# Column tiles of TensorE for the score blocks and the third application of a segmented attention kernel

### What is the reference?

```python
def step(carry, seg):
    mem, z = carry
    qq, kk, vv = seg
    sigma_q = jax.nn.elu(qq) + 1.0
    scores = jnp.einsum('bhsk,bhtk->bhst', qq, kk) / scale
    if CAUSAL:
        scores = jnp.where(causal_mask, scores, -jnp.inf)
    att_dot = jax.nn.softmax(scores, axis=-1) @ vv
    att_mem = sigma_q @ mem / (sigma_q @ z)
    sigma_k = jax.nn.elu(kk) + 1.0
    ...
    delta = vv - sigma_k @ mem / (sigma_k @ z)
    mem_new = mem + jnp.einsum('bhsk,bhsv->bhkv', sigma_k, delta)
    z_new = z + sigma_k.sum(axis=-2, keepdims=True).transpose(0, 1, 3, 2)
    att = beta * att_mem + (1.0 - beta) * att_dot
    out = att.reshape(Bsz, SEG, H * DV) @ Wo
    return ((mem_new, z_new), out)
```

### What does the change do?

The scores become eight 64x64 products for each head. The two halves of the output partitions (`lo` 0 and 1) get different blocks: the stationary operand has 64 columns and the output stands in 64 partitions of the bank. The mask product is made of two such halves too. The probabilities are then half as wide, and one transpose turns two of them; the blocks land in a `prob_t` that is zeroed once, by two copies for each head. The third application writes its two batches to different halves of the partitions in place of accumulating both with zero blocks between. Queries are stored in the order of the keys. In even steps both heads' scores now stand ahead of the sixth projection (`fill(5)`). There is also a small reordering of the set-up.

```diff
@@ -88,7 +88,7 @@
         looked_f = looked[:, :].bitcast(fp32)
         ident = sb("ident", [P, P])
         ident_b = sb("ident_b", [P, P], bf16)
-        mask_b = sb("mask_b", [P, P], bf16)
+        mask_b = sb("mask_b", [P, SEG], bf16)
         z_first = sb("z_first", [P, V1])
         small = sb("small", [P, 40])
         spare, eps_t = small[:, 0:7], small[:, 7:8]
...
@@ -108,7 +108,7 @@
         idx_now = sb("idx_now", [P, LW], i32, attn)
         hit = sb("hit", [P, 2, LW], fp32, attn)
         w_acc = sb("w_acc", [P, LW], fp32, attn)
-        prob = sb("prob", [P, HU, TPB, P], fp32, attn)
+        prob = sb("prob", [P, HU, TPB, SEG], fp32, attn)
 
 
         sig_k = sb("sig_k", [P, HU, KS], fp32, attn)
...
@@ -358,12 +354,12 @@
                                             base=0, pattern=[[-1, P]], channel_multiplier=1))
             in_turn(nc.gpsimd.tensor_copy(ident_b[:, :], ident[:, :]))
 
-            in_turn(nc.gpsimd.memset(mask_b[:, :], NEG))
-            for lo, col in ((0, SEG), (SEG, 0)):
-                part = mask_b[lo:lo + SEG, col:col + SEG]
-                in_turn(nc.gpsimd.memset(part, 0.0))
+            in_turn(nc.gpsimd.memset(mask_b[:, :], 0.0))
+            for lo in (0, SEG):
+                part = mask_b[lo:lo + SEG, :]
                 in_turn(nc.gpsimd.affine_select(out=part, in_=part, compare_op=ALU.is_ge, fill=NEG, base=0,
                                                 pattern=[[-1, SEG]], channel_multiplier=1))
+            in_turn(nc.gpsimd.memset(prob_t[:, :, :, :], 0.0))
 
             nc.gpsimd.memset(looked[:, :], -1).then_inc(pads_set, 1)
 
...
@@ -533,8 +529,7 @@
                 if i < 2:
                     copy(k_raw[:, h, :], src)
                 else:
-                    nc.scalar.activation(swapped(q_raw[:, h, :]), src.rearrange("p (k two s) -> p k two s", two=2, s=SEG),
-                                         ACT.Copy, scale=SCALE)
+                    nc.scalar.activation(q_raw[:, h, :], src, ACT.Copy, scale=SCALE)
                 if not (first and i < 2):
                     act.wait_ge(sig_done, 4 * w + i - 1)
 
...
@@ -554,7 +549,7 @@
             def softmax_exp(w, h):
                 act.wait_ge(max_done, 2 * w + h + 1)
                 for k in range(TPB):
-                    done = nc.scalar.activation(prob[:, h, k, :], sx[h][:, k * P:(k + 1) * P], ACT.Exp,
+                    done = nc.scalar.activation(prob[:, h, k, :], sx[h][:, k * SEG:(k + 1) * SEG], ACT.Exp,
                                                 bias=s_negmax[:, h, k:k + 1])
                 done.then_inc(prob_done, 1)
 
...
@@ -604,7 +599,11 @@
 
                 def pt(h):
                     act.wait_ge(pt_done, 2 * u + h + 1)
-                    copy(prob_t[:, h], tr[h][:, :].rearrange("p (k s) -> p k s", s=P)).then_inc(pt_out, 1)
+                    for lo in range(2):
+                        rows = slice(lo * SEG, (lo + 1) * SEG)
+                        halves = prob_t[rows, h].rearrange("p (k e) (c s) -> p k (e c) s", e=2, c=2)
+                        copy(halves[:, :, 2:0:-1] if lo else halves[:, :, 0:4:3],
+                             tr[h][rows, 0:2 * P].rearrange("p (k c s) -> p k c s", c=2, s=SEG)).then_inc(pt_out, 1)
 
                 def attT(h):
                     act.wait_ge(attT_done, 2 * u + h + 1)
...
@@ -619,7 +618,8 @@
                         else:
                             act.wait_ge(rden_done, 6 * u + 2 * (seg - 1) + h + 1)
                         rows = slice((1 - b) * SEG, (2 - b) * SEG)
-                        nc.scalar.activation(att_mem[rows, h, seg - 1, :], cb[h][rows, b * V1:b * V1 + DK],
+                        to = rows if seg == 1 else slice(b * SEG, (b + 1) * SEG)
+                        nc.scalar.activation(att_mem[to, h, seg - 1, :], cb[h][rows, b * V1:b * V1 + DK],
                                              ACT.Copy, scale=r_den[rows, h, b:b + 1])\
                             .then_inc(am_read if b else am_half, 1)
 
...
@@ -835,7 +833,7 @@
             def softmax_max(w, h):
 
                 dve.wait_ge(s_done, 2 * w + h + 1)
-                nc.vector.reduce_max(s_negmax[:, h, :], sx[h][:, :].rearrange("p (k t) -> p k t", t=P), AX.X,
+                nc.vector.reduce_max(s_negmax[:, h, :], sx[h][:, 0:TPB * SEG].rearrange("p (k t) -> p k t", t=SEG), AX.X,
                                      negate=True).then_inc(max_done, 1)
 
 
...
@@ -1076,11 +1076,15 @@
 
                 pe.wait_ge(proj_out, 6 * w + 2 + h + 1)
                 out_ = sx[h]
-                mm(out_[:, :].rearrange("p (k t) -> p k t", t=P), ident_b[:, :],
-                   mask_b[:, :].unsqueeze(1).to_broadcast((P, TPB, P)), start=True, stop=False)
+                for lo in range(2):
+                    mm(out_[lo * SEG:(lo + 1) * SEG, 0:TPB * SEG].rearrange("p (k t) -> p k t", t=SEG),
+                       ident_b[:, lo * SEG:(lo + 1) * SEG], mask_b[:, :].unsqueeze(1).to_broadcast((P, TPB, SEG)),
+                       start=True, stop=False)
                 for k in range(TPB):
-                    done = mm(out_[:, k * P:(k + 1) * P], q_raw[:, h, k * P:(k + 1) * P],
-                              k_raw[:, h, k * P:(k + 1) * P], start=False, stop=k == TPB - 1)
+                    for lo in range(2):
+                        at = (2 * (k - k % 2) + 2 * (lo ^ (k % 2)) + k % 2) * SEG
+                        done = mm(out_[lo * SEG:(lo + 1) * SEG, k * SEG:(k + 1) * SEG], q_raw[:, h, at:at + SEG],
+                                  k_raw[:, h, at:at + SEG], start=False, stop=k == TPB - 1)
                 done.then_inc(s_done, 1)
 
             def wo(n, part, out_):
...
@@ -1212,8 +1216,9 @@
                                           mem[:, h, b, :], start=True, stop=True)
                         else:
                             for a in range(2):
-                                done = mm(cb[h][:, 0:V1], sig[:, par, h, (4 + 6 * a) * SEG:(6 + 6 * a) * SEG],
-                                          mem[:, h, 1 - a, :], start=a == 0, stop=a == 1)
+                                block = 4 + 7 * a
+                                done = mm(cb[h][a * SEG:(a + 1) * SEG, 0:V1], sig[:, par, h, block * SEG:(block + 1) * SEG],
+                                          mem[:, h, 1 - a, :], start=True, stop=True)
                         done.then_inc(app_done, 1)
 
                 def pt(h):
...
@@ -1222,13 +1227,14 @@
                     else:
                         pe.wait_ge(skn_out, 2 * u + 2)
                     pe.wait_ge(prob_done, 2 * u + h + 1)
-                    for k in range(TPB):
-                        done = nc.tensor.transpose(tr[h][:, k * P:(k + 1) * P], prob[:, h, k, :], ident[:, :])
+                    for k in range(0, TPB, 2):
+                        done = nc.tensor.transpose(tr[h][:, k * SEG:(k + 2) * SEG],
+                                                   prob[:, h, k:k + 2, :].rearrange("p k s -> p (k s)"), ident[:, :])
                     done.then_inc(pt_done, 1)
 
                 def pv(h, b):
                     i = 2 * h + b
-                    pe.wait_ge(pt_out, 2 * u + h + 1)
+                    pe.wait_ge(pt_out, 2 * (2 * u + h + 1))
                     if b == 0:
                         if h == 0:
                             pe.wait_ge(prob_done, 2 * u + 2)
...
@@ -1254,7 +1260,8 @@
                     pe.wait_ge(att_done, 2 * u + h + 1)
                     pe.wait_ge(app_read, 6 + 6 * u + 4 + h + 1)
                     for k in range(TPB):
-                        done = nc.tensor.transpose(tr[h][:, :].rearrange("p (r b s a) -> p s b a r", b=BPB, s=TPB, a=NA)[:, k],
+                        rows = tr[h][:, :].rearrange("p (r b s a) -> p s b a r", b=BPB, s=TPB, a=NA)[:, k]
+                        done = nc.tensor.transpose(rows if k % 2 else rows[:, ::-1],
                                                    att[:, h, k, :], ident[:, :])
                     done.then_inc(attT_done, 1)
 
...
@@ -1297,10 +1304,12 @@
                 wo_part(1)
                 pv(1, 1)
                 apply(3)
-                fill(5)
                 if with_wo:
                     score(0)
-                score(1)
+                    score(1)
+                fill(5)
+                if not with_wo:
+                    score(1)
                 if not front:
                     pe.wait_ge(ft_out, NFT_GU)
                     gate_up(0, 0, (1,))
```

More of the change, by code:

```diff
@@ L209, in build @@
         NFT = NFT_GU + NC * NJ // 4
-        def swapped(t):
-            return t.rearrange("p (k two s) -> p k two s", two=2, s=SEG)[:, :, ::-1, :]
         def runs(t, tb, h):
@@ L686, in _ @@
                     split_hi(0, V_)
-                if i == 2:
+                if i == 3:
                     first_rstd(2)
@@ L803, in _ @@
             refine(1)
-            normalise(1)
-            aggregate(2)
             def betas_ready(n):
@@ L953, in step @@
                 pv(1, 1)
-                with_wo = t % 2 == 0
```

(9 more changed lines are left out.)

### Where does the old version spend its time?

One profiled execution on the slowest core, in us unless ns is written; L12 is line 12 of the kernel. 1 busy time (PEld: TensorE's weight loads), 2 busy tenths in 40 slices (PEclk: granted clock), 3 DMA queues, 4 the chain that ended last, 5 costly groups with the idle time before them and its releaser, 6 DMA issues.

```text
span 894.6 us, 19543 instructions
## 1 busy us (share of the span) xinstructions
PE 866.6 (97%) x6140; PEld 792.0 (89%) x6140; DVE 617.6 (69%) x1670; ACT 516.1 (58%) x1285; POOL 669.4 (75%) x603
## 2 busy tenths in 40 slices
PE   7999999999999999999999999999999999999997
PEld 4888988898989898998889888989898988899997
DVE  8787776878587877777677867786777766743322
ACT  5866665656565656665666646565656466633332
POOL 4999979876996879787978698769968799523323
PEclk9999999999999999999999999999999999999999
DMA  7400010000000010001000100001000000000112
GB/s 237 137 1 1 8 61 2 0 6 29 31 1 6 0 61 1 0 6 60 1 0 6 60 1 0 6 16 45 1 6 0 25 1 1 14 25 24 36 47 59
DMA packets 20986, 22.93 MB, mean 26 GB/s; under 512 B 1888, under 2 KB 18624, under 8 KB 20928
## 3 DMA queue, kind: packets, MB, share of 16 engines
q1 hardware_dynamic: 20928, 22.33, 8.0%
HBM read 15.76 MB, written 2.11 MB: 20 GB/s over the span
## 4 chain that ended last, share of the span: by engine, by line
PE 75%; DVE 13%; issue 5%; POOL 3%; ACT 2%; DVEq 0%; DMA 0%; POOLq 0%; ACTq 0%
PE pj L1028 9%; PE pj L1030 9%; PE pj L1029 9%; PE cb L1199 7%; PE cb L1211 6%; PE sx L1082 4%; PE sx L1029 4%; PE sx L1030 4%; PE sx L1028 4%; PE tr L1257 3%; PE sx L1239 3%; PE tr L1226 2%; DVE mem L874 2%; DVE att L911 2%; PE tr L1239 2%
## 5 line engine op out<-in xcount | busy, mean ns | idle before, releaser
L381 POOL TENSOR_SCALAR hit<-idx_now,small 128x544 f32<-128x544 int32 x128 | 281.1, 2196 | 9.5
L387 POOL TENSOR_TENSOR w_acc<-w_acc,hit 128x272 f32<-128x272 f32 x256 | 201.2, 807 | 13.2
L622 ACT ACTIVATE att_mem<-cb,small 64x128 f32<-64x128 f32 x256 | 92.7, 362 | 51.8 <-DVE small L882 45.6
L1028 PE MATMUL pj<-xT_hi,w_hi 128*128 128x512 f32 x254 | 111.0, 437 | 0.1
L889 DVE SCALAR_TENSOR_TENSOR delta<-cb,small,vb 64x128 f32<-64x128 f32 x256 | 89.7, 350 | 17.6 <-ACT att_mem L622 3.7
L1030 PE MATMUL pj<-xT_hi,w_lo 128*128 128x512 f32 x254 | 100.5, 396 | 0.0
L1029 PE MATMUL pj<-xT_lo,w_hi 128*128 128x512 f32 x254 | 99.9, 393 | 0.0
L557 ACT ACTIVATE prob<-sx,small 128x128 f32<-128x128 f32 x256 | 74.1, 391 | 39.3 <-DVE small L838 39.3
L487 ACT ACTIVATE v<-pj 128x512 f32<-128x512 f32 x64 | 37.6, 588 | 95.5 <-PE pj L1030 95.4
L480 POOL TENSOR_TENSOR hT_lo<-h_f,hT_hi 128x512 fp32r<-128x512 f32 x24 | 32.4, 1357 | 78.3 <-ACT hT_hi L487 78.3
L874 DVE TENSOR_TENSOR mem<-cb,mem 128x258 f32<-128x258 f32 x128 | 54.3, 425 | 48.5 <-PE cb L1199 46.5
(11 more groups left out here) (155 smaller groups left out, 2489.0 us busy)
## 6 DMA issues: line engine op xcount, KB each, us to landing
idx_now<-looked SPq DMA_DIRECT2D x8, 272.0 KB, 2.4
looked<-w_acc SPq DMA_DIRECT2D x8, 272.0 KB, 2.4
xn<-in_L_attn_x SPq DMA_DIRECT2D x4, 512.0 KB, 6.9
w_raw<-in_L_attn_Wk SPq DMA_DIRECT2D x8, 256.0 KB, 2.9
w_raw<-in_L_attn_Wq SPq DMA_DIRECT2D x8, 256.0 KB, 3.4
w_raw<-in_L_attn_Wv SPq DMA_DIRECT2D x8, 256.0 KB, 3.7
xn<-in_L_attn_Wo SPq DMA_DIRECT2D x1, 2048.0 KB, 8.2
x_in<-in_L_attn_x SPq DMA_DIRECT2D x16, 128.0 KB, 2.6
```

What stands on the lines that cost most here:

```text
L381: nc.gpsimd.tensor_scalar(hit[:, k % 2, :], idx_now[:, :], float(k), lut_bc[:, k:k + 1], ALU.is_equal, ALU.mult).then_inc(hit_done, 1)
L387: done = nc.gpsimd.tensor_tensor(w_acc[:, cols], w_acc[:, cols], hit[:, k % 2, cols], ALU.add)
L622: nc.scalar.activation(att_mem[rows, h, seg - 1, :], cb[h][rows, b * V1:b * V1 + DK], ACT.Copy, scale=r_den[rows, h, b:b + 1])\
L1028: mm(out_, a_hi, b_hi, start=first, stop=False)
```

### How fast was the old version?

| | |
|---|---|
| median of 3 runs | 896.88 us (896.6 to 897.53) |
| the profiled execution | 896.43 us, span 894.6 us |
| TensorE busy in the span (matmuls) | 866.6 us, 97% |
| TensorE weight loads | 792.0 us, 89% |
| VectorE / ScalarE / GpSimd busy | 617.6 / 516.1 / 669.4 us |
| share of TensorE in the chain that ended last | 75% |
| share of VectorE in that chain | 13% |

### Faster or slower?

Faster: a run takes 2.3% less time than it did.

The changed kernel takes 876.11 us (median of four runs, 875.49 to 877.85) where the kernel before took 896.74 us beside it: a ratio of 0.977 (95% interval 0.976 to 0.978), 20.6 us less. The prediction was 864 us.

The account below looks back on a forecast made before the run. TensorE was taken to bound the loop. Savings of 14 us (transposes), 7 (odd steps' scores) and 23 (even steps) make 44, against 10 for tile changes: 897 - 44 + 10 = 863, taken as 864 us, range 842 to 891.

Parts of the forecast that it names:

- TensorE bounds the loop, and less work there counts: Loop: TensorE busy 805 of 824 us; what shortens its stream counts one for one, until a step waits for VectorE.
- The column tiles overlap, and a head's scores save 0.45 us of 0.88: Score products of each head: two column tiles overlap, saving about 0.45 us of 0.88, though not all reaches the end.
- The third application saves 0.35 us in even steps and nothing in odd ones: Third application: overlap saves 0.35 us of 0.88, which counts in 16 even steps; in odd steps it becomes wait.
- The halved transposes of the probabilities save 14 us in full: Probability transposes: four fewer of 0.11 us in each of 32 steps, 14 us; called the surest term.
- In odd steps head 0's scores still count, 7 us, and the transposes with them: Odd steps: head 0's scores count, 16 x 0.45 = 7 us; halved transposes count in every step.
- In every step one way into column tiles and one way out count, 0.165 us each, 10 us: Entering and leaving column tiles: each drain up to 0.165 us, two counting in each of 32 steps, 10 us against the gain.
- The scores ahead of the sixth projection give 0.2 us in an even step: Even steps: scores moved ahead of the sixth projection save an estimated 0.2 us a step, part of 16 x 1.45 = 23 us.
- The split copy of the transposed probabilities lies off the path: ScalarE's copies of the transposed probabilities: two in place of one, off the path, with no time counted.

### Why was the prediction right in its direction and too hopeful in its size?

The main cause of the gain is that two column tiles of TensorE work at once, in a loop that TensorE bounds. Done one tile after the other, with the very same instructions, the score products made the kernel 15.8 us slower again, of a gain of 20.6. The loop has 32 steps; the even ones but the first hold the output projection, the odd ones don't. The prediction had 33 us. Of the 12 that are missing, about 7 are from the odd steps (0.56 us a step by the prediction's terms, 0.11 measured, times 16) and about 4.5 from the even ones (1.56 and 1.28).

- **TensorE bounds the loop, and less work there counts.** Right in even steps, and in odd ones up to the third update of the memory. Its busy time fell by 37.5 us and the span by 20.9; the other 16.6 are new waits. The attention transpose waits for VectorE's attention sum for 13.6 us where it was 5.2, and the applications for VectorE's memory addition for 10.8 us where it was 4.8.
- **The column tiles overlap, and a head's scores save 0.45 us of 0.88.** Right. Sixteen score instructions follow at 0.027 us where eight followed at 0.11: with its masks a head takes 0.58 us beside its neighbour in even steps, where it took 1.12.
- **The third application saves 0.35 us in even steps and nothing in odd ones.** Right. Put back to full width it cost 6.2 us; the even steps grew by 0.40 us and the odd ones by next to nothing.
- **The halved transposes of the probabilities save 14 us in full.** Too high. Done twice they cost 9.2 us, and an even step grew by 0.13 or 0.25 us where 0.44 was forecast; that is most of what even steps miss. In the step whose rows were read, head 1's count in full, while of head 0's about half ends in a wait, as the application behind them can't start before VectorE has made the memory addition.
- **In odd steps head 0's scores still count, 7 us, and the transposes with them.** This is the step that failed. With transposes and switching the prediction expected 0.56 us of each odd step, 9 us; the odd steps gave 0.11, 1.7 us in 15 (0.26 in 14 of them, and a loss in one). The gain was there at the third update, 0.5 us in both kinds of odd step. The third step of a pair of heads kept it to its end (21.02 to 20.54 us). The first lost it on the way to the attention transpose (18.01 to 17.88): from the third update to there it took 5.6 us before and 5.9 after, with VectorE at work without a gap in the changed kernel. And in the last pair of heads one odd step grew by 1.9 us: TensorE waited 2.64 us at the first update where it had waited 1.27, until just behind the end of GpSimd's product of the first values, and then ran at a granted clock of 0.50 for a short stretch.
- **In every step one way into column tiles and one way out count, 0.165 us each, 10 us.** The size of a pair was near: 0.17 us more on the way out and 0.10 on the way in, 0.27 together, against 0.33. The count was right for even steps, where everything in tiles stands in one row. With the scores behind the sixth projection again in even steps, which adds one more pair, the kernel lost 5.3 us. An odd step has three pairs (head 0's scores, the third application, head 1's scores), of which only the first lies ahead of the third update.
- **The scores ahead of the sixth projection give 0.2 us in an even step.** Near: 0.28, and the pair of changes that the order saves, 0.27 us, accounts for it.
- **The split copy of the transposed probabilities lies off the path.** It takes 0.77 us of ScalarE a head where the one copy took 0.60. The traces agree: in neither kernel does TensorE sit idle ahead of the products that read it.

The single costs don't add up to the gain: the four edits put back took 15.8, 9.2, 6.2 and 5.3 us, 36.5 together, of 20.6. That two pieces can end in the same wait, and that each edit moves VectorE against GpSimd, would explain it; no run puts two of them back together.

Not settled is how much of the odd steps' loss is VectorE's queue by itself and how much is its meeting with GpSimd. With the attention sum cut to one column the wait before the attention transpose went from 13.6 to 5.3 us and the odd steps became 0.4 to 0.5 us shorter, but a later step grew by 0.73 us, and the whole kernel gained 1.3 us only; its profiled execution also lost 4.9 us in one step of the first pair, behind a longer wait and at a lower granted clock. The same edit made to the kernel before gave 4.8 us. So the queue accounts for 2.6 us of the difference in the 14 odd steps ahead of the last pair. Nor did any run change GpSimd's work, so what is said of the last pair of heads is read from the traces and not shown.

### What carries over to other kernels?

- Two products of 64 output rows are worth putting into two column tiles when they stand next to each other in program order, alternating: the same sixteen instructions took 0.63 us alternating and 0.92 us one tile after the other.
- Put all work in tiles into one row. Each extra way out and in cost 0.27 us of TensorE's time, and one more in every second step made this kernel 5.3 us slower (4.2 us in those steps themselves).
- When the bound engine is busy 97% of the time, look step by step at what stands second. A share over the whole loop hid that in every second step TensorE already waited 0.23 to 0.38 us for VectorE at the attention transpose, and that work saved just ahead of such a wait is worth nothing.
- Look at the last steps of a loop as well. One step in which TensorE waited 1.4 us longer and then ran at a granted clock of 0.50 took back 1.9 us of a gain of 20.6.

### What did the runs show of the hardware?

**Two column tiles overlap fully even at 64 columns.** Instructions of the two tiles started 3 to 7 ns apart, and the next pair about 0.055 us later, when they alternated. Sixteen fp32 instructions of 64 columns follow at 0.027 us on average, half of the 0.053 us at which the application's 129 columns went in tiles and a quarter of the 0.11 us of the full array. One tile after the other, they followed at 0.058 us, but for three that ran beside the other tile's last. "TensorEngine Tiling (Array Packing)" of the Trainium skill, under Theoretical Speedup, gives up to 2x for a dimension of at most 64; the application, whose moving columns did not change, went from 0.11 to 0.053, so the trace agrees.

**A change between the full array and column tiles costs time.** It was 0.17 us on the way out (a projection product 0.22 us behind the last application product, where these follow each other at 0.053) and 0.10 on the way in (the mask product 0.21 us behind the projection's, in place of 0.11). The same page, under Key Properties, says that a change of the tiling mode drains TensorE; the rows agree that there is a gap at both ends.

**TensorE's granted clock can be lower behind a wait.** In the changed kernel TensorE sat idle for 2.64 us at one first update, and the granted clock was 0.50 (1.2 GHz) in the stretch behind it, from 701.8 to 705.2: four instructions took 2.06 us where they took 1.11 at a clock of 1.00, behind a wait of 1.27 us in the kernel before. A wait of 2.35 us at the same place, in the run with the even steps' scores behind the sixth projection, left the clock at 1.00, so the length of the wait alone doesn't tell.

**VectorE and GpSimd lengthen each other's instructions.** One and the same VectorE instruction (L823, two inputs, 256 columns) took 0.41 us in the changed kernel and 0.98 us in the run with the attention sum cut to one column, where an addition of GpSimd had started 0.32 us ahead of it; in the changed kernel it was GpSimd's instruction, started 0.24 us ahead, that took longer, 2.54 us in place of 2.10. "SBUF — State Buffer" of the Trainium skill, under Who interferes with whom, says that a VectorE instruction with two SBUF inputs contends with a GpSimd instruction that reads SBUF, and that the order of issue decides who is held up. The first case agrees, VectorE being held up by what had started before it; in the second GpSimd had started first as well and yet was the longer one, so the order of the starts, as the profile shows them, doesn't tell who pays.
